# Source counts of a graph layer summed on VectorE during the build of the adjacency matrix

**Profiler page.** How to read it: one execution, slowest core, us unless ns; L and a number is a source line. 1 busy time by engine, 2 the same in 40 slices (tenths; PEclk the granted TensorE clock), 3 DMA queues, 4 the chain that set the end, 5 groups by cost and what they waited for, 6 DMA issues and landing times.

```text
span 351.3 us, 5389 instructions
## 1 busy us (share of the span) xinstructions
PE 307.0 (87%) x1597; PEld 181.8 (52%) x1598; DVE 176.8 (50%) x373; ACT 104.9 (30%) x270; POOL 60.0 (17%) x81
## 2 busy tenths in 40 slices
PE   1675999999999789999995139999999999999983
PEld 0333555655555468888884124544454445444431
DVE  2669788777876515353443752333334334433430
ACT  2022245543554644443423001121123112211210
POOL 4311101111110000000000377511112211111121
PEclk9998999999999999999998558999999999999999
DMA  7999900000000090101013979910000010000000
GB/s 187 385 325 387 371 12 3 2 0 0 0 0 2 3 354 36 60 30 60 30 54 70 389 228 362 319 60 27 30 20 30 3 46 34 1 28 30 3 0 1
DMA packets 16150, 34.96 MB, mean 100 GB/s; under 512 B 1939, under 2 KB 2293, under 8 KB 15977
## 3 DMA queue, kind: packets, MB, share of 16 engines
q1 hardware_dynamic: 12911, 26.33, 21.0%
q0 software_dynamic: 3104, 8.10, 7.8%
q10 hardware_dynamic: 120, 0.34, 0.3%
HBM read 29.56 MB, written 7.43 MB: 105 GB/s over the span
## 4 chain that ended last, share of the span: by engine, by line
PE 43%; issue 33%; POOL 11%; DVE 5%; DMA 3%; ACT 2%; POOLq 1%; ACTq 1%; DVEq 0%
PE bankA L1043 14%; PE bankC L999 9%; PE bankB L993 8%; POOL mid L424 5%; POOL result L433 5%; PE bankA L976 4%; PE bankB L1074 2%; DMA mid<-src_long,starts 2%; POOL taker L378 2%; PE bankR L964 2%; DVE ring L667 1%; PE bankT L1068 1%; DMA dst_long<-tail 1%; PE bankT L984 1%; ACT chunk L445 1%
## 5 line engine op out<-in xcount | busy, mean ns | idle before, releaser
L1171 PE MATMUL bankB<-w_sb,xTs 128*128 x136 | 64.1, 616 | 0.9 <-ACT xTs L567 0.8
L1180 PE MATMUL bankA<-w_sb,part 128*128 x136 | 61.3, 593 | 1.3 <-ACT part L574 1.3
L667 DVE TENSOR_TENSOR ring<-iota,lists 128x2560 f16<-128x2560 f16 (+1 forms) x40 | 52.9, 1364 | 5.2 <-PE bankA L976 5.1
L1043 PE MATMUL bankA<-beta,lhs 128*128 128x512 f32 x200 | 51.7, 402 | 0.0
L1171 PEld LDWEIGHTS bankB<-w_sb,xTs 128*128 128x128 f32 x136 | 25.6, 198 | 27.6 <-issue 27.6
L1043 PEld LDWEIGHTS bankA<-beta,lhs 128*128 128x128 f32 x200 | 35.8, 188 | 6.6
L993 PE MATMUL bankB<-w_graph,xTs 128*128 128x512 f32 x80 | 38.7, 628 | 0.6 <-issue 0.3
L1180 PEld LDWEIGHTS bankA<-w_sb,part 128*128 128x128 f32 x136 | 24.6, 190 | 26.4 <-issue 26.4
L999 PE MATMUL bankC<-w_graph,xTs 128*128 128x512 f32 x80 | 37.7, 617 | 0.0
L574 ACT ACTIVATE part<-bankC,b_col 128x128 f32<-128x128 f32 x68 | 19.4, 368 | 55.9 <-PE bankC L1187 55.9
L881 DVE COPY hid<-bankB 128x512 f32<-128x512 f32 x17 | 11.8, 692 | 45.0 <-PE bankB L1171 45.0
(11 more groups left out here) (151 smaller groups left out, 323.9 us busy)
## 6 DMA issues: line engine op xcount, KB each, us to landing
w_sb<-in_L_ffn_W SPq DMA_DIRECT2D x16, 1024.0 KB, 13.8
node_rows<-xrow SPq DMA_DIRECT2D x10, 257.0 KB, 2.9
xrow<-in_x SPq DMA_DIRECT2D x9, 256.0 KB, 9.2
xrow<-in_L_ffn_b SPq DMA_DIRECT2D x1, 2048.0 KB, 14.2
w_graph<-in_L_gnn_wn SPq DMA_DIRECT2D x4, 256.0 KB, 7.0
w_graph<-in_L_gnn_wc SPq DMA_DIRECT2D x1, 1024.0 KB, 9.4
tabs<-tables POOLq DMA_DIRECT2D x1, 342.5 KB, 4.4
mid<-node_rows,node_i POOLq DMA_INDIRECT x17, 8.0
```

The source lines that it names most:

```text
L667: last = V.tensor_tensor(ring[:, h, :, lo:lo + n].rearrange("p t (b a) -> p t b a", a=2), iota_pairs[:, 0:n // 2, :].unsqueeze(1).broadcas ...
L1043: last = mm(bankA[par][:, :], lhs[:, par, d, :], beta[:, a, d, :], start=d == 0 and a == 0, stop=True, skip_group_check=True)
L1171: last = mm(bankB[:, :], xT[:, c * P:(c + 1) * P], w1_sb[:, bass.ds(e * (KC * H) + c * H, H)], start=c == 0, stop=c == KC - 1)
L1180: last = mm(bankA[0][:, :], hidT[:, c * P:(c + 1) * P], w2_sb[:, bass.ds(e * (KC * H) + c * H, H)], start=c == 0, stop=c == KC - 1)
```

**Starting point.**

- median of three runs: 355.74 us (354.02 to 356.59)
- profiled execution: 353.12 us, span 351.3 us
- granted TensorE clock, mean: 0.96
- TensorE busy: 307.0 us (87%)
- VectorE busy: 176.8 us (50%)
- ScalarE busy: 104.9 us (30%)

**Task.**

```python
edge_index = jnp.stack([src, dst])
# _L0_gnn_ref, on layernorm(x): 1250 nodes of 512 features, 41250 edges
alpha = x @ wc
beta = x @ wn
sums = segment_sum(beta[dst], src)
counts = segment_sum(ones_like(src), src)
gamma = sums / counts[:, None]
return alpha + gamma + bias
# then x = x + that, layernorm, and a top-1 of 8 feed-forward experts, also added to x
```

**Modification.** VectorE sums each chunk over its 128 destinations as soon as all four banks of it are in `chunk`, one sum for each of its 128 x 10 sources, and adds up the ten chunks and the padding, and takes the reciprocals, once, before the first block of sums. The ten one-column products of each block and the two small operations on their result are gone. The VectorE loop over bodies is unrolled by two, for the two buffers of `chunk`, and ScalarE waits for the count of a chunk before it overwrites its buffer.

```diff
+        chunk_counts = sb("chunk_counts", [P, NT, SB], f32)
+        src_counts = sb("src_counts", [P, NT], f32)
+        src_shares = sb("src_shares", [P, NT], f32)
...
             def bank_evac(c, q, par):
                 act.wait_ge(s("tiles_done"), c * 2 + (q // 2 + 1))
+                if q == 0 and (not isinstance(c, int) or c > 1):
+                    act.wait_ge(s("chunk_counted"), c - 1)
...
+            def count_chunk(c, par):
+                dve.wait_ge(s("bank_out"), (c + 1) * QB)
+                V.tensor_reduce(chunk_counts[:, bass.ds(c, 1), :].squeeze(1), chunk[:, par, :, :], AX, ALU.add).then_inc(s("chunk_counted"), 1)
+
-            def body(i, final=False):
+            def body(i, par, first=False, final=False):
                 one_hots(i - 1, 0)
+                if not first:
+                    count_chunk(i - 2, par)
                 if not final:
                     dve.wait_ge(s("xn_ready"), i + 1)
...
-            body(1)
+            body(1, 1, first=True)
...
-            with dve.Fori(2, NT - 1) as i:
-                body(i)
-            body(NT - 1, final=True)
+            with dve.Fori(1, NT // 2 - 1) as m:
+                body(m * 2, 0)
+                body(m * 2 + 1, 1)
+            body(NT - 2, 0)
+            body(NT - 1, 1, final=True)
             one_hots(NT - 1, 0)
             one_hots(NT - 1, 1)
             add_alpha(NT - 1)
+            count_chunk(NT - 2, 0)
+            count_chunk(NT - 1, 1)
...
                 def graph_out(i, par):
-                    c = Chain(dve, s("dve_fast"), i * 4)
+                    c = Chain(dve, s("dve_fast"), 2 + i * 2)
...
-                    dve.wait_ge(s("counts_done"), i + 1)
-                    c.link(V.tensor_tensor(count[:, :], bankA[2 + par][:, 0:1], padding[:, bass.ds(i, 1)], ALU.add))
-                    c.link(V.reciprocal(rcount[:, :], count[:, :]))
...
-                    V.scalar_tensor_tensor(part[:, :], bankA[par][:, :], rcount[:, 0:1], Xi, ALU.mult, ALU.add).then_inc(s("x1_ready"), 1)
+                    V.scalar_tensor_tensor(part[:, :], bankA[par][:, :], src_shares[:, bass.ds(i, 1)], Xi, ALU.mult, ALU.add).then_inc(s("x1_ready"), 1)
...
+                dve.wait_ge(s("chunk_counted"), NT)
+                c.link(V.tensor_reduce(src_counts[:, :], chunk_counts[:, :, :].rearrange("p c s -> p s c"), AX, ALU.add))
+                c.link(V.tensor_tensor(src_counts[:, :], src_counts[:, :], padding, ALU.add))
+                V.reciprocal(src_shares[:, :], src_counts[:, :]).then_inc(s("shares_ready"), 1)
...
                 def sums(i, par, first=False):
-                    for d in range(NT):
-                        last = mm(bankA[2 + par][:, 0:1], adj[:, d, bass.ds(i * P, P)], onesb[:, 0:1], start=d == 0,
-                                  stop=d == NT - 1, skip_group_check=True)
-                    last.then_inc(s("counts_done"), 1)
                     pe.wait_ge(s("lhs_ready"), i + 2)
```

More of the change, by code:

```diff
@@ L269, in build @@
             var_ready std_ready rstd_ready xn_ready bias_added xT_turned xT_ready beta_done beta_hi
-            beta_rest lhs_ready alpha_done alpha_added hot_ready tiles_done bank_out turned turned_out
-            sums_checked checks_summed flag_ready dve_pre took took_slow counts_done sums_done x1_ready
+            beta_rest lhs_ready alpha_done alpha_added hot_ready tiles_done bank_out chunk_counted turned turned_out
+            sums_checked checks_summed flag_ready dve_pre took took_slow shares_ready sums_done x1_ready
             x1_kept dve_fast dve_slow var2_ready std2_ready xn2_ready xn2_turned xT2_ready logits_done
@@ L727, in graph_out @@
                 def graph_out(i, par):
-                    c = Chain(dve, s("dve_fast"), i * 4)
+                    c = Chain(dve, s("dve_fast"), 2 + i * 2)
                     Xi = X[:, bass.ds(i, 1), 0:H].squeeze(1)
-                    dve.wait_ge(s("counts_done"), i + 1)
-                    c.link(V.tensor_tensor(count[:, :], bankA[2 + par][:, 0:1], padding[:, bass.ds(i, 1)], ALU.add))
-                    c.link(V.reciprocal(rcount[:, :], count[:, :]))
                     dve.wait_ge(s("sums_done"), i + 1)
                     wait_for(dve, s("x1_kept"), i)
-                    V.scalar_tensor_tensor(part[:, :], bankA[par][:, :], rcount[:, 0:1], Xi, ALU.mult, ALU.add).then_inc(s("x1_ready"), 1)
+                    V.scalar_tensor_tensor(part[:, :], bankA[par][:, :], src_shares[:, bass.ds(i, 1)], Xi, ALU.mult, ALU.add).then_inc(s("x1_ready"), 1)
                     dve.wait_ge(s("x1_ready"), i + 1)
                     second_norm(i, c)
-                    assert c.n == 4
+                    assert c.n == 2
+                c = Chain(dve, s("dve_fast"))
+                dve.wait_ge(s("chunk_counted"), NT)
+                c.link(V.tensor_reduce(src_counts[:, :], chunk_counts[:, :, :].rearrange("p c s -> p s c"), AX, ALU.add))
+                c.link(V.tensor_tensor(src_counts[:, :], src_counts[:, :], padding, ALU.add))
+                V.reciprocal(src_shares[:, :], src_counts[:, :]).then_inc(s("shares_ready"), 1)
+                dve.wait_ge(s("shares_ready"), 1)
                 graph_out(0, 0)
```

**Outcome.** New time over old: 1.064, so slower.

| | before | after |
|---|---|---|
| median of five runs | 356.59 us (354.02 to 357.59) | 377.61 us (376.33 to 381.72) |
| profiled execution | 353.12 us | 381.72 us |
| granted TensorE clock, mean | 0.96 | 0.927 |
| VectorE busy | 176.8 us | 192.6 us |

The ratio of after to before is 1.064, with a 95% interval of 1.0589 to 1.0691: slower by 21 us. Times here are medians of all executions, while a ratio and its interval come from the fast ones alone, those within 1.5% of the fastest of their kernel, so that a ratio is not the quotient of two medians. The clock and the busy times in the table are those of the profiled execution. The one after is the slowest of its five; the others had a mean granted clock of 0.937 or 0.938, so its loss by the clock is larger than the usual one.

The account below looks back on a forecast made before the run. TensorE, busy nearly all the build, was taken as the bound, with VectorE only a little ahead. 355.7 us plus 22 for late transposes minus 3.5 for removed products gave 374 us, range 366 to 382.

Parts of the forecast that it names:

- VectorE's queue moves as a whole: In the build, statistics and alpha fall behind the count's wait for four banks; the transpose is late in seven bodies, 22 us.
- The reduction's size: In VectorE's queue, the count of a chunk reduces 1280 elements, estimated at 1.5 us.
- The delay of a body: TensorE's transpose waits from 93.21 to about 96.4 us: 3.2 us in each body i = 2 to 8, 22 us.
- the prediction's sum: VectorE's queue after the banks: count to 91.2, statistics and alpha to 93.0, one-hots to 95.6, normalizing to 96.3 us.
- The clock: In the stretched build, some granted clock may also be lost; no time was given for it.
- What the removal gives back: In the stage of sums, dropping ten one-column products, 0.41 us a block, gives back 3 to 4 us over ten blocks.
- The sum: Whole kernel: 355.7 + 22 - 3.5 = 374 us; slower by over 1% had chance 0.94.
- The other side: Banks out before VectorE arrives, reduction fits its 2 us idle a body: 352 us; faster by over 1% had chance 0.03.

**Why the prediction was right.**

**The cause.** The change made the kernel 21 us slower, 377.61 against 356.59 us, because its reduction stands in VectorE's in-order queue at a place where the banks that it reads are not out yet, ahead of the statistics and the normalizing of the next block, for which TensorE waits. Three further kernels show this; beside them the kernel before took 354.75 us. With the same reduction moved behind the normalizing, in the same body, the kernel took 351.64 us, 3.1 us less than before. With the wait alone, and no reduction, it took 365.59 us, 10.8 us more. With the reduction alone, at the changed kernel's place but on a chunk that was ready, it took 356.9 us, and TensorE had none of the new waits in the loop. Two of these three also keep the loop that is unrolled by two, so the unrolling is not the cause.

**VectorE's queue moves as a whole.** The prediction said that statistics and the addition of alpha would fall behind the wait, and that the transpose would come late in seven bodies. The trace has exactly these seven new waits of TensorE, 17.5 us in total, and VectorE idle for 31.3 us before eight of the reductions. The addition of alpha ran at 99.15 us, though its product had ended at 94.50 us and VectorE had nothing to do from then to 96.83 us, because the waiting reduction stood ahead of it. The Trainium skill, PSUM — Partial Sum Buffer, Engine vs sequencer instructions, says that VectorE's queue is a strict FIFO; the trace agrees.

**The reduction's size.** It was put at 1.5 us from a smaller reduction and the statistics; it took 1.48 to 1.49 us for 1280 f16 elements in each partition, 1.16 ns each. The one-hots, comparisons of f16 in the same loop, write 2560 and 2000 elements in 2.60 us together, 0.57 ns each. The Trainium skill, VectorE: DVE Perf Modes, The perf-mode tier table, says that `tensor_reduce` has only its slowest mode whatever the type. For f16 the trace agrees: an element costs twice what it does in the one-hots.

**The delay of a body.** It was put at 3.2 us. At the full clock a body, from one transpose to the next, went from 9.94 us in the mean to 12.65 us, 2.7 us more. The wait alone made it 11.47 us, so some 1.5 us are the wait and 1.2 us the reduction behind it. From ScalarE's first copy of the last two banks to the transpose the prediction's sum gives 7.7 us, and the trace has 7.3 us (95.73 to 103.06), since each operation starts some 0.1 us before the one ahead of it is shown to end. This term was 0.5 us a body too high, some 3 us over seven bodies: 19 us in place of 22.

**The clock.** The prediction named a loss of granted clock but gave it no time; this is the term that was missing. TensorE was idle for 2.2 to 2.8 us in each body, and in the profiled execution the granted clock fell to its lower level for part of four of the six steady bodies (a mean of 0.88 in those), which took 14.2 to 14.3 in place of 12.65 us: 6.6 us in all. The first body that counts lost 1.3 us beside its delay (granted clock 0.81), the products behind the last transpose of the build 1.7 us (0.70), and the turning of the last chunk into `adj` 2.6 us (0.64 in place of 1.00). The first and the last of these three stretches also had a lower clock in the kernel that counts nothing, where the build is that of before (0.76 in place of 0.85, and 0.64), so they are not shown to be the change's. The four terms are 12.2 us together, and 353.12 + 19 + 12.2 - 2.4 us for the removed products gives 381.9 us; this execution took 381.72 us. The other four, at a mean clock of 0.937 or 0.938 in place of 0.927, were 4 to 5 us faster. In the medians the sum without the clock is 355.7 + 19 - 2.4 = 372.3 us, which leaves 5.3 us; that the clock took them is inferred by subtraction and not shown.

**What the removal gives back.** 3 to 4 us were expected from the ten one-column products, 0.41 us of weight loading a block. A block became 0.28 us shorter (6.20 to 5.92 us), and the whole stage of sums 2.4 us. Part of the loading had lain under the router's products: in one block before, it ran from 149.21 to 149.62 us, and they from 148.51 to 149.46 us. Without any count the kernel took 352.35 us against 354.75 us. The term had the right sign and was about 1 us too large.

**The sum.** The delay was 3 us too high, the gain 1 us too high, and the clock, to which the 5 us left over in the medians most likely go, was left at nothing. The mechanism was the predicted one; that 374 us came within 3.6 us of 377.61 us is in part luck, since the misses partly cancel.

**The other side.** The prediction's way to a faster kernel was that the banks are out before VectorE gets there. In this place they were not; behind the normalizing they were, and the kernel took 351.64 us where 352 us had been named. The idea of the change is sound, and its place in the queue is what failed.

**What to carry to other kernels.**

In a queue that runs in order, a new instruction costs its wait as well as its work, and both are paid by whatever stands behind it; ask first whether anything behind it is on the path. Put it at the point where its inputs are certainly there and where the engine waits anyway, here between a normalizing and a subtraction that waited for ScalarE. An engine that is idle for 2 us in each body has room for 1.5 us of work only in the right place.

**What the runs showed of the hardware.**

TensorE's granted clock has two levels here, 2.4 and 1.2 GHz, and it fell in loops where TensorE had a short idle gap in every body. In the kernel before, and with the count behind the normalizing, TensorE was idle for 0.4 us of the 59.66 us of six steady bodies, and the granted clock was 1.00 there. With the wait alone, five bodies behind gaps of 1.0 to 1.5 us kept their length to 0.01 us, and one behind a gap of 1.88 us took 13.18 us in place of 11.47 us (0.87). In the changed kernel, the four bodies that ran at 0.88 stood behind gaps of 2.57 to 2.77 us, and the two that kept the full clock behind gaps of 2.20 and 2.37 us; yet the products behind the last transpose ran at 0.70 behind a gap of 2.27 us, so the length of the gap alone does not sort them. These are one trace of each kernel. All products with `wc`, which stand right behind the gap, before and after (busy us, mean ns, idle time before):
```profile
L999 PE MATMUL bankC<-w_graph,xTs 128*128 128x512 f32 x80 | 37.7, 617 | 0.0
L1017 PE MATMUL bankC<-w_graph,xTs 128*128 128x512 f32 x80 | 46.1, 731 | 0.0
```
The same eighty products were busy for 8.4 us more. So a wait can cost more than its own length: here 2.7 us of delay became 4.4 us in a body where the clock fell.
